# Constant products on TensorE in three waits between the scan block and attention 2

## The diff under test

TensorE gets a helper that issues a product of two float32 constants, `ones` (128x128) and two quarters of `sel` (128x256), into a bank of PSUM from which nobody reads it. It is called with 3 products behind the wait for the last state update, ahead of the first transpose; with 3 behind the third transpose, ahead of the wait for `xn`; and with 14 behind the last query product. No semaphore is touched, and the data that the other instructions read and write are the same.

```diff
@@ -1301,8 +1301,14 @@
                 pe.wait_ge(s_ti, (b + 1) * (QT - 1))
                 project_block(QT - 1)
 
+                def idle(n, bank):
+
+                    for _ in range(n):
+                        pe.matmul(ps[:, bank, 0:2 * P], ones[:, :], sel[:, 0:2, :], start=True, stop=True)
+
                 pe.wait_ge(s_tj, (b + 1) * (QT - 1))
                 pe.wait_ge(s_h, LEAD + (b + 1) * (QT - 1))
+                idle(3, 1)
                 for i in range(QT):
                     pe.wait_ge(s_xs1, b * QT + i + 1)
                     for k in range(DT):
@@ -1310,12 +1316,14 @@
                     if i >= QT - 2:
                         mm.then_inc(s_xst1, 1)
                     if i == QT - 2:
+                        idle(3, 1)
                         pe.wait_ge(s_xn1, 2 * DT * b + DT)
                         for item in LASTQ:
                             project_q1(item, 0, i * P + P)
                 pe.wait_ge(s_xn1, 2 * DT * (b + 1))
                 for item in LASTQ:
                     project_q1(item, (QT - 1) * P, T).then_inc(s_proj, 1)
+                idle(14, 6)
                 front = list(FRONT)
```

## The computation

```python
# per sequence: x 512x256, ctx 1601x256
x = layernorm(x + attention0(x, ctx, mask))        # 16 heads of 16, masked softmax
# scan block (Mamba2): 8 heads of 64, state 128
zxbcdt = rms(x) @ in_proj_w
y = scan(decay, dt * xh, Bm, Cm) + D_skip * xh
u = rms(y * silu(z), gnorm_w)
h = x + u @ out_proj_w                             # 512x512 @ 512x256
# attention 2: 8 heads of 32
q = layernorm(h) @ Wq
k, v = ctx @ Wk, ctx @ Wv
scores = (q @ k.T) / sqrt(32)
out = h + softmax(where(pad_mask, -1e9, scores)) @ v @ Wo
```

## Where the time went without the edit

| | |
|---|---|
| time, 3 runs | median 8531.65 us (8529.68 to 8582.14) |
| profiled execution | 8575.43 us, its span 8573.7 us |
| TensorE matmul busy | 7569.0 us, 88% of the span, 36836 instructions |
| VectorE busy | 5271.8 us, 61% |
| ScalarE busy | 3404.6 us, 40% |
| mean granted TensorE clock | 0.918 of full speed |
| chain that ended last | TensorE 69%, VectorE 12%, issue 8%, ScalarE 4%, DMA 3% |
| L1155, both parts | 103.9 us busy, 35.5 us idle before |
| L1309 | 25.5 us busy, 28.0 us idle before |
| L996 | 754.3 us busy, 255.7 us idle before, 155.1 of it on the DMA of `q1hl` |

### Profiler output for the unedited kernel

The page is one execution under the profiler, slowest core; times in us unless marked ns, Lnnn a source line. Parts: engine busy times, 40 slices in busy tenths (PEclk is TensorE's granted clock), DMA queues, the critical chain, the costliest instruction groups (busy, mean ns, idle before and its releaser), DMA issues.

```text
span 8573.7 us, 127838 instructions
## 1 busy us (share of the span) xinstructions
PE 7569.0 (88%) x36836; PEld 3405.5 (40%) x37156; DVE 5271.8 (61%) x12605; ACT 3404.6 (40%) x4278; POOL 1911.1 (22%) x1864
## 2 busy tenths in 40 slices
PE   3989889898998989989898898989989899898998
PEld 0343433434334353433534334343343434335343
DVE  3666565665666666666665656656666666666656
ACT  0424435343352434535244352433524345252443
POOL 3040130402203031130401304022030311304113
PEclk6989989898998989989899898989989899898998
DMA  3142230423314142231422304233141332314223
GB/s 72 27 80 38 40 67 12 80 38 51 58 22 75 30 64 54 36 56 27 78 40 37 67 14 80 38 49 60 21 76 30 59 57 36 55 30 73 45 36 62
DMA packets 230668, 422.29 MB, mean 49 GB/s; under 512 B 37209, under 2 KB 128251, under 8 KB 229769
## 3 DMA queue, kind: packets, MB, share of 16 engines
q1 hardware_dynamic: 227927, 413.21, 28.2%
q10 hardware_dynamic: 2048, 0.53, 0.0%
HBM read 191.17 MB, written 8.54 MB: 23 GB/s over the span
## 4 chain that ended last, share of the span: by engine, by line
PE 69%; DVE 12%; issue 8%; ACT 4%; DMA 3%; SPq 2%; POOL 1%; DVEq 1%; ACTq 0%; POOLq 0%
PE ps L1049 12%; PE ps L976 11%; PE ps L938 8%; PE ps L1019 7%; PE ps L1022 6%; DVE mx L1659 5%; PE ps L1024 3%; PE ps L1054 3%; PE ps L996 2%; ACT PR L1430 2%; PE ps L1205 2%; PE ps L1168 2%; PE ps L1259 1%; DVE ps L1694 1%; DMA qst<-qhl 1%
## 5 line engine op out<-in xcount | busy, mean ns | idle before, releaser
L1430 ACT ACTIVATE PR<-ps 128x1024 f32<-128x1024 f32 x2496 | 2501.8, 1023 | 2474.8 <-PE ps L1022 1249.3
L1630 DVE CUSTOM_DVE_ANT_0 ps<-ps,maskq 128x402 f32<-128x402 f32 x4203 | 2410.4, 588 | 1522.7 <-PE ps L976 1378.6
L1049 PE MATMUL ps<-PR,vbuf 128*32 128x512 f32 x9984 | 1343.3, 610 | 28.9 <-ACT PR L1430 24.0
L976 PE MATMUL ps<-kst,qst 96*128 96x402 bf16 (+1 forms) x3115 | 1020.5, 341 | 104.6 <-DVE mx L1630 74.4
L1659 DVE TENSOR_REDUCE mx<-ps 128x2 f32<-128x804 f32 x1024 | 934.0, 988 | 197.2 <-PE ps L996 195.1
L1022 PE MATMUL ps<-maskk,identb 128*128 128x512 bf16 x2592 | 984.4, 380 | 0.0
L996 PE MATMUL ps<-kst,qst 100*128 100x402 f32 x2048 | 754.3, 496 | 255.7 <-DMA qst<-q1hl 155.1
L1019 PE MATMUL ps<-qst,kst 99*128 99x512 bf16 x2496 | 916.8, 381 | 12.5 <-ACT PR L1430 5.2
L1024 PE MATMUL ps<-qst,kst 102*128 102x512 f32 x1664 | 767.3, 525 | 100.2 <-ACT PR L1430 70.8
L976 PEld LDWEIGHTS ps<-kst,qst 96*128 96x128 bf16 x3115 | 281.9, 97 | 1196.1 <-DVE mx L1630 828.8
L756 POOL MEMSET kst<- 96x252 f32 (+1 forms) x34 | 8.7, 255 | 3021.2 <-PE ps L1049 2974.2
(11 more groups left out here) (198 smaller groups left out, 7913.3 us busy)
## 6 DMA issues: line engine op xcount, KB each, us to landing
kst<-khl SPq DMA_DIRECT2D x300, 200.1 KB, 7.6
stage<-in_maskt SPq DMA_DIRECT2D x204, 256.0 KB
stage<-in_mask SPq DMA_DIRECT2D x204, 201.0 KB
kst<-khl SPq DMA_DIRECT2D x96, 402.0 KB, 8.6
kst<-khl SPq DMA_DIRECT2D x96, 398.5 KB, 11.3
ctxs<-in_ctxt SPq DMA_DIRECT2D x17, 1601.0 KB, 17.6
qst<-q1hl SPq DMA_DIRECT2D x96, 256.0 KB
win_s<-in_w_in SPq DMA_DIRECT2D x16, 1288.0 KB, 5.9
```

What stands on the lines that cost most here:

```text
L976: pe.matmul(ps[:, bank, 0:w], QS[gi][0:KROWS, h, i * P:(i + 1) * P], KS[gi][0:KROWS, h, c0:c0 + w], start=True, stop=True).then_inc(s_raw, 1)
L1049: mm = pe.matmul(ps[32 * j:32 * j + 32, 6, :], l, PR[:, t % 2, j, :], start=(t == 0), stop=(t == KT - 1), tile_position=(0, 32 * j))
L1430: nc.scalar.activation(PR[:, t % 2, 2 * half:2 * half + 2, :], ps[:, bank:bank + 2, :], ACT.Exp, scale=scale).then_inc(s_p, 1)
L1630: nc.vector.tensor_tensor_reduce(src, src, maskq[:, i, c0:c0 + w], 1.0, -3.0e38, ALU.add, ALU.max, mx[:, c, h * QT + i:h * QT + i + 1]).th ...
```

## A guess before measuring

A chain from output product through queries to raw scores paced by VectorE was taken to bound the kernel. 8531.65 - 42 (query product) - 3 (third lot) gave about 8487 us, range 8462 to 8522.

## Measured

New time over old: 0.9961, so close to no change.

| | before | after |
|---|---|---|
| median | 8573.0 us (19 runs, 8529.57 to 8582.14) | 8524.99 us (19 runs, 8519.19 to 8533.46) |
| profiled span | 8573.7 us | 8527.6 us |
| mean granted clock in it | 0.918 | 0.933 |

The ratio after to before over all executions is 0.9961 (95% interval 0.9949 to 0.9974), so the kernel is 0.39% faster. The two medians alone differ by more, 48.0 us or 0.56%, since the kernel before has no single time and its median lies in the longer of two groups. Of its 19 executions 6 took 8529.57 to 8531.73 us and 13 took 8569.57 to 8582.14 us. The median of 8531.65 us that was known at first, of three runs, belongs to the short group, and the profiled execution, 8575.43 us, to the long one. The kernel after has one group.

What follows compares the result with a forecast made beforehand.

Steps and rivals of the forecast that it cites:

- The query product: Behind the two short waits: lots 1 and 2 keep the clock full, first query part 5.49 to about 2.7 us.
- The sum: Whole kernel: 42 us from the query product in 16 sequences and 3 us from the third lot, off 8531.65 us.
- The third lot: 14 products in the 9.71 us wait ahead of the raw scores: little gain, 0.2 us per sequence, 3 us in all.
- That savings add up: Whole loop: some 2.6 us and 0.2 us saved per sequence were taken straight off the kernel's time over 16 sequences.
- The way to slower: All three waits: constants fail to hold the clock, lots overrun by some 4.5 us per sequence, about 8604 us; no own chance.

## Review

### Why the prediction missed, and what the change really does

**What the kernel gains.** The added products come in three lots: 3 in the wait of 1.75 us behind the last output product, 3 in the wait of 1.32 us ahead of the first query product, and 14 in the wait of 9.7 us for the DMA ahead of the raw scores. In the profiled executions a sequence takes 518.8 us with them, where 12 of 15 took 522.2 us without. The main cause is TensorE's clock, which no longer falls to 1.2 GHz ahead of the query product: 2.85 of the 3.4 us are in the query part, and 0.5 us in the raw scores. That alone is not enough. With the first two lots and without the third the query product is just as fast and every sequence still takes 522.2 us; with the first and the third, and without the second, 11 of 15 take 518.8 us.

**The query product.** It was said that the first two lots fit into their waits and take the first part of the queries from 5.49 to about 2.7 us. It took 2.85 us; the lots took 1.46 us each and put nothing off. With the first of the lots of 3 as the only addition, the product was just as fast. The Trainium skill, "TensorE: Matmul & The Clock Gate", Part 1, has the low clock as the default, which activity lifts; the 2.85 us behind filled waits against 5.49 us behind empty ones agree.

**The sum: the base.** The forecast took 45 us from 8531.65 us. But 8531.65 us was the time of another pattern of the same kernel: its executions lie near 8530 us at a mean clock of 0.925 or 0.926 and near 8575 us at 0.918, and the rows came from one of 8575.43 us. The step that failed is subtracting what rows of a long execution show from the time of a short one. The page had it in plain sight: span 8573.7 us under a median of 8531.65. From the median of 19 executions, 8573.0 us, the same 45 us would have led to 8528 us, 3 us over the 8524.99 us measured. Against the short group the change gains only 5 to 7 us; no execution of that group was profiled, so where they come from is not shown.

**The sum: its size.** Between the two profiled spans lie 8573.7 - 8527.6 = 46.1 us, and the forecast had 45. That is in part luck. The forecast had 2.8 us in each of 16 sequences; the traces have some 3.4 us in 13 of them and about nothing in the three that were short already. And 3.0 of the 46.1 us lie ahead of the first place at which the change acts.

**The third lot.** It was said to bring 0.2 us in each sequence, since VectorE paces the raw scores. That ground holds only in part: VectorE is busy for 57.6 of their 62.3 us in a long sequence of the kernel before, but in a short one, with 5.3 us less at half clock, the raw scores take 60.4 us for the same work. The conclusion is wrong. Without the 14 products every sequence has 522.2 us, although the first two lots save their 2.85 us in it: the raw scores then take 62.9 us and not 61.8, and attention 2 takes 136.0 us and not 133.8, with 5.8 us more at half clock, in stretches far behind the change. That kernel had a median of 8578.83 us against 8556.53 us, a ratio of 1.0033 over all executions, for it has none of the short sequences that the kernel before has. The 14 products as the only addition brought nothing either: 8561.11 against 8556.53 us, a ratio of 1.0014.

**That savings add up.** This is the assumption beneath the sum, and the runs refute it. Wherever the loop repeated evenly, a sequence was 518.8 or 522.2 us long, whatever had been taken out or put in; single sequences at which the pattern changed had 515.0 to 523.6 us. The 2.85 us that the lots of 3 alone save left it at 522.2; so did 2.2 us put back by 5 more products ahead of the query product (8579.37 us). Two more products in the same place of the whole change put the raw scores off by 0.9 us; the sequences then alternated, 517.4 to 517.9 and 519.9 to 520.2 us, with a mean of 518.9 and not 518.8 us (8532.32 us). What gives way is the clock: its falls come at places that shift against the work, and a stretch of half clock more or less in the raw scores or in attention 2 makes up the difference. In attention 2, a stretch of 3.4 us in which TensorE was busy for 2.22 was followed by a fall in one kernel and by full clock in another. The Trainium skill, on the same page and in the same part, calls the gate's activity window free-running, so that the number of slow products at the start of one kernel varies from run to run. The kernel before, with 8530.13 to 8588.89 us at mean clocks of 0.926 to 0.916 on one chip, agrees in so far as its clock varies from execution to execution. That the rise of the clock behind the raw scores ties each sequence to the chip's own rhythm is the likely reason for the two lengths; it is argued from the lengths and was not isolated.

**The way to slower.** It was priced at half clock for the lots themselves, 8604 us. The constants held the clock (1.46 us for 6 instructions and 6.21 for 28), so this did not come up. The real way to slower was another, a lot left out: with only the lots of 3 every sequence has the 522.2 us of a long one.

### What to carry to other kernels

Compare the profiled execution's own time with the median before any sum; where they differ by more than the gain that is looked for, ask for more executions and lay the mean granted clock beside each, since rows hold for their own pattern only. Where TensorE's clock changes many times in a loop, a saving of a few microseconds is not a gain until the whole loop's length is read: split a sequence at four or five instructions and look for what grew elsewhere. Products of constants can hold the clock over a short wait, as here, but each lot has to be judged with the others in place.

### What was not expected of the hardware

- The same program, on one chip, took 8530 to 8533 us in 11 executions of 25 and up to 8588.89 us in the others, with mean clocks of 0.926 to 0.916 beside them; on the other chip most executions lay between.
- With the 14 products alone an execution of 8570.19 us had a mean clock of 0.926; the kernel before, on the same chip, had 0.919 at 8568.37 us. In a long sequence the 6.8 us of half clock that went lie where TensorE waits for a DMA.
- Added work in the chain, 2.2 us in each of 16 sequences, cost 0.5 us in all between two medians (8579.37 against 8578.83 us, on two chips whose medians of the kernel before are 3.5 us apart).
